# Token statistics batch by batch in four bank pairs, their sums accumulated by ACT, with separate banks for the first query transposes and the channel root ahead of a rounding

## The chip, the cores and the metric

The kernel runs as one program on all 8 cores of one Trainium2 chip. Each core computes four of the 32 batches and reads all frames, because the channel statistics are taken over every batch. The metric is the device time in microseconds of the slowest core. Engine names: PE is TensorE, ACT is ScalarE, DVE is VectorE, POOL is GpSimd, SP is SyncE.

## The reference

A frame convolution with batch normalisation, then an attention layer with low-rank query and key/value projections that are each layer-normalised, then a mixture of eight experts. What this case touches is the start of the attention: the layer norm of each token and the two layer norms behind the projections.

```python
def reference(x, ...):
    h = _L0_tok_ref(x, W, b, gamma, beta)          # relu(conv), normalised per channel over all batches
    h = h + _L0_attn_ref(_layernorm(h, axis=-1), ...)
    h = h + _L0_ffn_ref(_layernorm(h, axis=-1), ...)
    return h

def _reference_tuple_inner(x, W_dq, W_uq, W_qr, W_dkv, W_ukv, W_kr, W_o, q_ln_g, q_ln_b, kv_ln_g, kv_ln_b):
    cq = layernorm(x @ W_dq, q_ln_g, q_ln_b)       # 64 columns
    Q, Qr = cq @ W_uq, apply_rope(cq @ W_qr)
    ckv = layernorm(x @ W_dkv, kv_ln_g, kv_ln_b)   # 85 columns
    K, V = split(ckv @ W_ukv)
    Kr = apply_rope(x @ W_kr)
    scores = q @ k.T * scale                       # causal, 8 heads
    out = softmax(scores) @ v
    return out @ W_o.T
```

## The kernel before

A core holds four batches of 252 tokens (B = 4, T = 252); a tile is 126 tokens (TILE), two per batch. Features lie on partitions for the convolution and the projections, tokens on partitions for the statistics and the attention.

**Channel statistics.** PE convolves 16 chunks, ACT applies relu, DVE takes `bn_stats`. Behind the last chunk DVE aggregates (L732), ACT takes the root of the variance (L484, `vecs[:, 10:11]`), DVE turns it into a scale and a bias per channel (L743 to L749). Meanwhile PE multiplies the weights together in `fold()`, and ACT and DVE round the results into high and low parts: `stat_hi`/`stat_lo` (L480, L740) and `proj_hi`/`proj_lo` (L482, L956). In ACT's order the root stands behind the rounding of `proj_hi`.

**Normalised tokens.** `hs_hi` (ACT, L487) and `hs_lo` (DVE L952 for batch 0, POOL L413 for batches 1 to 3) are the high and low parts of the normalised tokens. `GROUPS = ((0, 1), (1, B))` sets these two groups. Products of split numbers are three matmuls each (`three`, L1080 to L1082).

**Token statistics.** `stat(g)` on PE multiplies each tile of the group by 278 columns (STAT_W: 128 centred features, 64 query columns, 85 key/value columns, 1 spare) into bank j for tile j. `square(g)` on ACT squares the whole group in one instruction (L492), `token_sums(g)` on DVE adds up the three column ranges (L757), `token_var(g)` makes three variances per token in four dependent steps (L764 to L768), `token_root(g)` on ACT (L497) and `token_rstd(g)` on DVE (L776, L703 to L705) give the inverse roots. Group 0 is batch 0, group 1 the other three, whose six tiles take banks 2 to 7.

**Projection and transposes.** `project(b)` on PE gives queries, keys and values in banks 0 and 1 (b = 1: 4 and 5). `scale(b)` on DVE applies the inverse roots (L791 to L805), POOL rotates (L382, L385), `slots_high(b)` (ACT, L507, L512) and `slots_low(b)` (DVE, L815) round into high and low parts, and `to_stack(b, k)` on PE transposes them (L1164), k = 0 and 1, both in banks TR and TR + 1, which are 0 and 1. ACT (L519) and DVE (L822) each move one of the two banks to `stack`. Then `score(b, k)` (L1188 to L1200) and DVE's maxima `neg_maximum` (L833) follow.

**The order** of each engine's queue is written out by hand; engines wait on semaphores. `keep_warm(n, bank)` issues n matmuls of 512 columns on the tile `idle` (L1111); their results are never read. The counts come from `WARM`. Around the change PE's queue is: the fold, 3 idle matmuls, `stat(0)`, `project(0)`, 8 idle, `stat(1)`, 8 idle, `to_stack(0, 0)`, `project(1)`, 5 idle, `to_stack(0, 1)`, 8 idle, then the loop that begins with `score(0, 0)`. ACT's is: `square(0)`, `token_root(0)`, `slots_high(0)`, `square(1)`, the two moves, `token_root(1)`, and a small Exp that brings the table load (L583). DVE's ends with the moves, `token_var(1)` and `token_rstd(1)` around them, then `scale(1)` and the maxima.

Of the kernel before, what the change touches and what calls it, by code (L numbers as in the profile page):

```python
# [6 lines left out]
F32 = mybir.dt.float32  # L7
F32R = mybir.dt.float32r
BF16 = mybir.dt.bfloat16
ALU = mybir.AluOpType  # L10
# [5 lines left out]
B = B_ALL // CORES  # L16
# [44 lines left out]
GROUPS = ((0, 1), (1, B))  # L61
WARM = (8, 5, 8, 5, 8, 3, 6, 8, 8, 4)
# [31 lines left out]
def build(nc, A, out):  # L94
    ctx = ExitStack()
    with ctx:
# [125 lines left out]

        TR = 0
# [37 lines left out]
        def group_tiles(g):  # L261

            return slice(2 * GROUPS[g][0], 2 * GROUPS[g][1])

# [44 lines left out]
        def _(pool):  # L309
# [95 lines left out]
            for k in range(2):  # L405
# [3 lines left out]
            pool.tensor_scalar(group(h, 1), group(relu_own, 1), vecs[:, 8:9], vecs[:, 9:10], ALU.mult, ALU.add)\  # L409
                .then_inc(s_normed1, 1)  # L410
            pool.wait_ge(s_normed1, 1)
            pool.wait_ge(s_hs_hi, 2)
            pool.tensor_tensor(group(hs_lo, 1), group(h, 1), group(hs_hi, 1).bitcast(F32), ALU.subtract)\  # L413
                .then_inc(s_hs_lo1, 1)
# [43 lines left out]
        def _(act):  # L458
# [21 lines left out]
            act.activation(stat_hi[:, :], bank(4, D, STAT_W), ACT.Identity).then_inc(s_fold_hi, 1)  # L480
            act.wait_ge(s_fold, 3)
            act.activation(proj_hi[:, :], bank(5, D, PROJ_W), ACT.Identity).then_inc(s_fold_hi, 1)  # L482
            act.wait_ge(s_bn, CONV_CH + 1)
            act.activation(vecs[:, 10:11], vecs[:, 3:4], ACT.Sqrt).then_inc(s_root, 1)  # L484
# [4 lines left out]
            def square(g):  # L489
                act.wait_ge(s_stat, g + 1)  # L490
                tiles = group_tiles(g)
                act.activation(squares[:, tiles, :], ps[0:TILE, tiles, 0:STAT_W], ACT.Square).then_inc(s_square, 1)  # L492

            def token_root(g):
                act.wait_ge(s_varis, g + 1)
                tiles = group_tiles(g)
                act.activation(sums[:, :, tiles], varis[:, :, tiles], ACT.Sqrt).then_inc(s_root, 1)  # L497
# [17 lines left out]
            def move_stack(b, k):  # L515
# [4 lines left out]
                               bank(TR, 2 * SLOT, 4 * TILE).rearrange("p (a b) -> p a b", a=4), ACT.Identity)\  # L520
# [53 lines left out]

            square(0)
            token_root(0)
            slots_high(0)
            square(1)
            move_stack(0, 0)
            move_stack(0, 1)  # L580
            token_root(1)

            act.activation(warm[:, 1:2], cell[0:TILE, 0:1], ACT.Exp)  # L583
            act.wait_ge(s_pick, 16)
# [106 lines left out]
        def _(dve):  # L691
# [60 lines left out]
            def token_sums(g):  # L752

                dve.wait_ge(s_square, g + 1)
                tiles = group_tiles(g)
# [810 lines left out]
```

## Time and profile before

| | us |
|---|---|
| median of the 2 runs shown (158.32 to 158.95) | 158.63 |
| the profiled execution | 158.61 |
| its span, slowest core (core 4; the cores 155.3 to 156.2) | 156.2 |
| PE busy (matmuls), 834 instructions | 141.9 |
| DVE busy, 240 instructions | 103.5 |
| ACT busy, 148 instructions | 87.4 |
| POOL busy, 100 instructions | 55.1 |
| idle matmuls L1111 | 23.1 |

Times in the trace count from the first instruction of the core. The span leaves out what lies around the first and the last instruction, 2.4 us here. A busy PE is not a PE at its peak, and some of its records can be missing. A row of the timeline gives the start, the length, the engine, the line of the kernel, the operation, the tiles out and in, their shape and the count; in brackets the time for which the engine had stood idle and what ended it. Neighbouring instructions of one engine overlap a little in it.

### The profile page before, as it was taken

How to read it: one execution, taken by the hardware profiler on the slowest of the kernel's cores; microseconds unless marked ns; L12 is line 12 of the kernel's file. 1: busy time of each engine (PE TensorE's matmuls, PEld its weight loads, DVE VectorE, ACT ScalarE, POOL GpSimd, SP SyncE). 2: the span in 40 equal slices, each digit the busy share in tenths (PEclk: the TensorE clock that was granted, in tenths of full speed). 3: DMA queues.
4: the chain of work that ended last, by engine and by line, in shares of the span. 5: the costliest groups of instructions: out<-in, count | busy, mean ns of one | idle time of the engine just before them, and what ended most of it. 6: DMA issues, size and time to landing. Idle time of an engine off the chain costs nothing.

```text
span 155.9 us, 2402 instructions; the slowest of 8 cores (155.3 to 156.2 us)
## 1 busy us (share of the span) xinstructions
PE 143.1 (92%) x834; PEld 96.8 (62%) x840; DVE 103.4 (66%) x240; ACT 87.4 (56%) x148; POOL 55.1 (35%) x100
## 2 busy tenths in 40 slices
PE   6897999889998999899899669999999999999991
PEld 1342456557665577668466448688668878788840
DVE  4005877667789658689564632845778976899921
ACT  3133964523456226647436653988479899697200
POOL 7203605365519839334205721000202505274000
PEclk9999999999999999999999999999999999999999
DMA  4999996000000000000000000000000000010001
GB/s 141 192 285 309 332 317 257 0 4 4 0 0 2 4 2 0 0 6 0 2 4 1 1 0 0 6 0 0 0 0 0 4 0 0 0 68 0 0 0 66
DMA packets 2547, 7.83 MB, mean 50 GB/s; under 512 B 444, under 2 KB 1240, under 8 KB 2280
## 3 DMA queue, kind: packets, MB, share of 16 engines
q1 hardware_dynamic: 2392, 7.62, 16.4%
q8 instruction: 6, 0.10, 0.2%
q10 hardware_dynamic: 144, 0.07, 0.2%
q14 instruction: 5, 0.04, 0.1%
HBM read 7.14 MB, written 0.52 MB: 49 GB/s over the span
## 4 chain that ended last, share of the span: by engine, by line
PE 75%; DMA 8%; DVE 8%; ACT 3%; issue 3%; SPq 1%; POOL 1%; DVEq 0%; POOLq 0%
PE ps L1080 11%; PE ps L1082 10%; PE ps L1081 10%; DMA frames<-in_frames_dram 8%; PE ps L1111 7%; PE ps L1123 5%; PE ps L1358 4%; PE ps L1164 3%; PE ps L1328 2%; DVE neg_max L833 2%; PE ps L1248 2%; PE ps L1197 2%; DVE stack L822 2%; ACT p L536 1%; PE ps L1272 1%
## 5 line engine op out<-in xcount | busy, mean ns | idle before, releaser
L1111 PE MATMUL ps<-idle 128*128 128x512 bf16 x82 | 23.8, 408 | 1.6 <-DVE idle L707 1.3
L1018 DVE TENSOR_TENSOR act_f<-act_f,ps 128x1008 f32<-128x1008 f32 x16 | 18.9, 1201 | 7.7 <-PE ps L1328 7.7
L639 ACT ACTIVATE act_f<-ps,ffn_pack 128x504 f32<-128x504 f32 x32 | 19.7, 688 | 2.3 <-PE ps L1082 2.3
L833 DVE TENSOR_REDUCE neg_max<-ps 126x2 f32<-126x504 f32 (+1 forms) x24 | 15.2, 676 | 3.8 <-PE ps L1200 3.2
L451 POOL TENSOR_TENSOR act_lo<-act_f,act_hi 128x1008 fp32r<-128x1008 f32 x4 | 11.0, 2738 | 19.1 <-ACT act_hi L648 19.1
L1123 PE MATMUL ps<-frames,conv_in 128*128 128x504 f32 x32 | 16.1, 639 | 1.7 <-DMA frames<-in_frames_dram 1.0
L1111 PEld LDWEIGHTS ps<-idle 128*128 128x128 bf16 x88 | 8.4, 105 | 11.0 <-issue 4.4
L536 ACT ACTIVATE p<-ps 126x504 f32<-126x504 f32 x24 | 13.0, 586 | 3.6 <-PE ps L1221 2.7
L648 ACT ACTIVATE act_hi<-act_f 128x1008 fp32r<-128x1008 f32 x12 | 12.5, 1050 | 3.5 <-DVE act_f L1018 2.7
L1080 PE MATMUL ps<-xh,w_hi 128*128 128x504 f32 x32 | 12.9, 405 | 0.0
L1082 PE MATMUL ps<-xh,w_lo 128*128 128x504 f32 x32 | 12.5, 391 | 0.0
L1081 PE MATMUL ps<-xl,w_hi 128*128 128x504 f32 x32 | 12.5, 390 | 0.0
L469 ACT ACTIVATE relu_other<-ps,conv_in 128x504 f32<-128x504 f32 x14 | 9.3, 678 | 5.1 <-PE ps L1123 3.3
L1123 PEld LDWEIGHTS ps<-frames,conv_in 128*128 128x128 f32 x32 | 6.3, 207 | 8.7 <-issue 4.2
L723 DVE BATCH_NORM_STATS2 bn<-relu_other 128x6 f32<-128x504 f32 x14 | 8.9, 674 | 1.6 <-ACT relu_other L469 1.6
L1024 DVE TENSOR_TENSOR act_lo<-act_f,act_hi 128x1008 fp32r<-128x1008 f32 x8 | 9.6, 1203 | 0.2 <-ACT act_hi L648 0.2
L395 POOL TENSOR_TENSOR held<-held 1x1 f32<-1x1 f32 x12 | 2.2, 183 | 20.7 <-ACT p L536 20.6
L1080 PE MATMUL ps<-act_hi,w_hi 128*128 128x504 f32 x24 | 9.4, 392 | 0.0
L1082 PE MATMUL ps<-act_hi,w_lo 128*128 128x504 f32 x24 | 9.4, 391 | 0.0
L1081 PE MATMUL ps<-act_lo,w_hi 128*128 128x504 f32 x24 | 9.4, 391 | 0.0
L1164 PE MATMUL ps<-eye_r,slots 126*128 126x126 f32 x64 | 9.2, 284 | 0.1
L397 POOL TENSOR_SCALAR_AFFINE_SELECT p<-p 126x504 f32<-126x504 f32 (+1 forms) x12 | 9.2, 768 | 0.0
(230 smaller groups left out, 297.4 us busy)
## 6 DMA issues: line engine op xcount, KB each, us to landing
frames<-in_frames_dram SPq DMA_DIRECT2D x3, 768.0 KB, 12.4
w_raw<-in_we_dram SPq DMA_DIRECT2D x1, 1024.0 KB, 16.5
w<-in_we_dram SPq DMA_DIRECT2D x1, 1024.0 KB, 18.3
frames<-in_frames_dram SPq DMA_DIRECT2D x1, 704.0 KB, 16.8
frames<-in_frames_dram SPq DMA_DIRECT2D x2, 256.0 KB, 3.8
frames<-in_frames_dram SPq DMA_DIRECT2D x1, 512.0 KB, 7.1
pack<-in_pack_dram SPq DMA_DIRECT2D x1, 493.0 KB, 10.6
out_dram<-total SPq DMA_DIRECT2D x1, 252.0 KB, 2.1
```

Source lines behind the costliest of these rows:

```text
L451: pool.tensor_tensor(act_lo[n % ACTS][:, :, :], act_f[n % ACTS][:, :, :], act_hi[k % HIGHS][:, :, :].bitcast(F32), ALU.subtract).then_inc( ...
L536: act.activation(dst, src, ACT.Exp, scale=SCALE).then_inc(s_exp, 1)
L639: act.activation(act_f[p][:, half, :], bank(UP + 2 * (n % 2) + half, D, CH), ACT.Gelu, bias=be1[:, 2 * e + half:2 * e + half + 1]).then_in ...
L648: act.activation(act_hi[k % HIGHS][:, :, :], act_f[n % ACTS][:, :, :], ACT.Identity)\
L833: V.tensor_reduce(dst, src, AX.X, ALU.max, negate=True).then_inc(s_max, 1)
L1018: V.tensor_tensor(both, both, share, ALU.mult).then_inc(s_weighed, 1)
L1080: mm(dst, w_hi, x_hi, start=first, stop=False)
L1081: mm(dst, w_hi, x_lo, start=False, stop=False)
L1082: return mm(dst, w_lo, x_hi, start=False, stop=last)
L1111: mm(bank(k, 128, 512), idle[:, 0:128], idle[:, :], start=True, stop=True)
L1123: mm(bank(c % 4, D, CH), conv_w, chunk(frames, c), start=True, stop=True).then_inc(s_conv, 1)
L1164: last = mm(bank(TR + t, D, TILE, j * TILE), src, eye_r[:, :], start=True, stop=True)
```

## The change

`GROUPS` becomes three groups for the roundings of the tokens: batch 0, batch 1, batches 2 and 3. POOL does two normalisations and two low parts in place of one each. The statistics now go batch by batch: `stat(b)` puts the two tiles of batch b into a bank pair of its own (banks 0, 4, 2 and 6 and the next). For batch 0 the squares and DVE's sums stay. For batches 1 to 3 ACT squares each tile in three pieces (128, 64 and 85 columns), each with an accumulated sum (`accum_out`) into `sums`; DVE's second `token_sums` is gone. Variances and roots of batches 1 to 3 are still taken together. The variance has one dependent step less. `to_stack(0, 1)` uses banks 6 and 7 instead of 0 and 1. The channel root stands ahead of the rounding of `proj_hi` in ACT's queue. In the queues, `square(1)` comes ahead of `token_root(0)`, `square(2)` and `square(3)` ahead of `slots_high(0)`, and the Exp with its table load ahead of the two moves; on DVE, `token_var(1)` comes ahead of `slots_low(0)`. PE's idle matmuls between the fold and `score(0, 0)` go from 3 + 8 + 8 + 5 + 8 to 7 + 2, and two later runs of 5 become 6.

```diff
@@ -58,8 +58,8 @@
...
 WIDE = 256
-GROUPS = ((0, 1), (1, B))
-WARM = (8, 5, 8, 5, 8, 3, 6, 8, 8, 4)
+GROUPS = ((0, 1), (1, 2), (2, B))
+WARM = (2, 7, 2, 6, 8, 0, 6, 8, 8, 4)
 PREPARED = 10
@@ -220,6 +220,7 @@
...
 
+        STAT = (0, 4, 2, 6)
         TR = 0
@@ -258,9 +259,13 @@
...
 
-        def group_tiles(g):
-
-            return slice(2 * GROUPS[g][0], 2 * GROUPS[g][1])
+        def later_tiles(g):
+
+            return slice(2, 2 * B) if g else slice(0, 2)
+
+        def stack_bank(b, k):
+
+            return M0 if (b, k) == (0, 1) else TR
@@ -406,12 +411,14 @@
...
             pool.wait_ge(s_bn, CONV_CH + 2)
-            pool.tensor_scalar(group(h, 1), group(relu_own, 1), vecs[:, 8:9], vecs[:, 9:10], ALU.mult, ALU.add)\
-                .then_inc(s_normed1, 1)
-            pool.wait_ge(s_normed1, 1)
-            pool.wait_ge(s_hs_hi, 2)
-            pool.tensor_tensor(group(hs_lo, 1), group(h, 1), group(hs_hi, 1).bitcast(F32), ALU.subtract)\
-                .then_inc(s_hs_lo1, 1)
+            for g in (1, 2):
+                pool.tensor_scalar(group(h, g), group(relu_own, g), vecs[:, 8:9], vecs[:, 9:10], ALU.mult, ALU.add)\
+                    .then_inc(s_normed1, 1)
+            for g in (1, 2):
+                pool.wait_ge(s_normed1, g)
+                pool.wait_ge(s_hs_hi, g + 1)
+                pool.tensor_tensor(group(hs_lo, g), group(h, g), group(hs_hi, g).bitcast(F32), ALU.subtract)\
+                    .then_inc(s_hs_lo1, 1)
             split_weights(2)
@@ -478,22 +485,29 @@
...
             act.activation(stat_hi[:, :], bank(4, D, STAT_W), ACT.Identity).then_inc(s_fold_hi, 1)
+            act.wait_ge(s_bn, CONV_CH + 1)
+            act.activation(vecs[:, 10:11], vecs[:, 3:4], ACT.Sqrt).then_inc(s_root, 1)
             act.wait_ge(s_fold, 3)
             act.activation(proj_hi[:, :], bank(5, D, PROJ_W), ACT.Identity).then_inc(s_fold_hi, 1)
-            act.wait_ge(s_bn, CONV_CH + 1)
-            act.activation(vecs[:, 10:11], vecs[:, 3:4], ACT.Sqrt).then_inc(s_root, 1)
             act.wait_ge(s_bn, CONV_CH + 2)
...
                                bias=vecs[:, 9:10]).then_inc(s_hs_hi, 1)
-            def square(g):
-                act.wait_ge(s_stat, g + 1)
-                tiles = group_tiles(g)
-                act.activation(squares[:, tiles, :], ps[0:TILE, tiles, 0:STAT_W], ACT.Square).then_inc(s_square, 1)
+            def square(b):
+                act.wait_ge(s_stat, b + 1)
+                if b == 0:
+                    act.activation(squares[:, 0:2, :], ps[0:TILE, 0:2, 0:STAT_W], ACT.Square).then_inc(s_square, 1)
+                    return
+                for t in range(2):
+                    tile = 2 * b + t
+                    for k, (at, n) in enumerate(((0, D), (D, Q_PROJ), (D + Q_PROJ, KV_PROJ))):
+                        last = act.activation(squares[:, tile, at:at + n], bank(STAT[b] + t, TILE, n, at), ACT.Square,
+                                              accum_out=sums[:, k, tile:tile + 1])
+                last.then_inc(s_square, 1)
 
...
                 act.wait_ge(s_varis, g + 1)
-                tiles = group_tiles(g)
+                tiles = later_tiles(g)
                 act.activation(sums[:, :, tiles], varis[:, :, tiles], ACT.Sqrt).then_inc(s_root, 1)
@@ -517,7 +531,7 @@
...
                 act.activation(stack[b % 3][:, 1 - k, :, 0:TILE],
-                               bank(TR, 2 * SLOT, 4 * TILE).rearrange("p (a b) -> p a b", a=4), ACT.Identity)\
+                               bank(stack_bank(b, k), 2 * SLOT, 4 * TILE).rearrange("p (a b) -> p a b", a=4), ACT.Identity)\
                     .then_inc(s_tr_act, 1)
@@ -573,14 +587,16 @@
...
             square(0)
+            square(1)
             token_root(0)
+            square(2)
+            square(3)
             slots_high(0)
-            square(1)
+            token_root(1)
+
+            act.activation(warm[:, 1:2], cell[0:TILE, 0:1], ACT.Exp)
             move_stack(0, 0)
             move_stack(0, 1)
-            token_root(1)
-
-            act.activation(warm[:, 1:2], cell[0:TILE, 0:1], ACT.Exp)
             act.wait_ge(s_pick, 16)
@@ -749,30 +765,35 @@
...
 
-            def token_sums(g):
-
-                dve.wait_ge(s_square, g + 1)
-                tiles = group_tiles(g)
+            def token_sums():
+
+                dve.wait_ge(s_square, 1)
                 for k, (at, n) in enumerate(((0, D), (D, Q_PROJ), (D + Q_PROJ, KV_PROJ))):
-                    V.tensor_reduce(sums[:, k, tiles], squares[:, tiles, at:at + n], AX.X, ALU.add).then_inc(s_prep, 1)
+                    V.tensor_reduce(sums[:, k, 0:2], squares[:, 0:2, at:at + n], AX.X, ALU.add).then_inc(s_prep, 1)
                 count[s_prep] += 3
+                dve.wait_ge(s_prep, count[s_prep])
 
             def token_var(g):
-                dve.wait_ge(s_prep, count[s_prep])
-                tiles = group_tiles(g)
+                if g == 1:
+                    dve.wait_ge(s_square, B)
+                tiles = later_tiles(g)
                 v, w, x = varis[:, :, tiles], rwork[:, :, tiles], sums[:, :, tiles]
-                link(V.tensor_scalar(v[:, 0, :], x[:, 0, :], 1.0 / D, EPS, ALU.mult, ALU.add))
-                link(V.tensor_scalar(w[:, 0, :], v[:, 0, :], EPS, None, ALU.mult))
-                link(V.scalar_tensor_tensor(v[:, 1, :], x[:, 1, :], 1.0 / Q_PROJ, w[:, 0, :],
-                                            op0=ALU.mult, op1=ALU.add))
+                V.tensor_scalar(w[:, 0, :], x[:, 0, :], EPS / D, EPS * EPS, ALU.mult, ALU.add).then_inc(s_prep, 1)
+                V.tensor_scalar(v[:, 0, :], x[:, 0, :], 1.0 / D, EPS, ALU.mult, ALU.add).then_inc(s_prep, 1)
+                count[s_prep] += 2
+                dve.wait_ge(s_prep, count[s_prep] - 1)
+                V.scalar_tensor_tensor(v[:, 1, :], x[:, 1, :], 1.0 / Q_PROJ, w[:, 0, :], op0=ALU.mult, op1=ALU.add)\
+                    .then_inc(s_prep, 1)
+                count[s_prep] += 1
                 V.scalar_tensor_tensor(v[:, 2, :], x[:, 2, :], 1.0 / KV_PROJ, w[:, 0, :],
...
                 dve.wait_ge(s_varis, g + 1)
+                dve.wait_ge(s_prep, count[s_prep])
                 dve.wait_ge(s_root, g + 2)
-                tiles = group_tiles(g)
+                tiles = later_tiles(g)
                 link(V.reciprocal(rstd[:, :, tiles], sums[:, :, tiles]))
@@ -820,7 +841,7 @@
...
                 V.tensor_copy(stack[b % 3][:, 1 - k, :, TILE:],
-                              bank(TR + 1, 2 * SLOT, 4 * TILE).rearrange("p (a b) -> p a b", a=4)).then_inc(s_tr_dve, 1)
+                              bank(stack_bank(b, k) + 1, 2 * SLOT, 4 * TILE).rearrange("p (a b) -> p a b", a=4)).then_inc(s_tr_dve, 1)
@@ -957,16 +978,15 @@
...
             V.tensor_copy(v_bias[:, :], bank(7, D, 1, 300)).then_inc(s_fold_lo, 1)
-            token_sums(0)
+            token_sums()
             token_var(0)
...
             scale(0)
+            token_var(1)
             slots_low(0)
-            token_sums(1)
+            token_rstd(1)
             move_stack(0, 0)
-            token_var(1)
             move_stack(0, 1)
-            token_rstd(1)
             for i in range(B - 1):
@@ -1127,14 +1147,17 @@
...
             keep_warm(WARM[5], M0)
-            def stat(g):
-
-                pe.wait_ge((s_hs_lo, s_hs_lo1)[g], 1)
-                pe.wait_ge(s_fold_lo, 4 if g == 0 else 7)
-                tiles = group_tiles(g)
-                for j in range(tiles.start, tiles.stop):
-                    t = slice(j * TILE, (j + 1) * TILE)
-                    last = three(bank(j, TILE, STAT_W), hs_hi[:, t], hs_lo[:, t], stat_hi[:, :], stat_lo[:, :])
+            def stat(b):
+
+                if b == 0:
+                    pe.wait_ge(s_hs_lo, 1)
+                    pe.wait_ge(s_fold_lo, 4)
+                else:
+                    pe.wait_ge(s_hs_lo1, min(b, 2))
+                    pe.wait_ge(s_fold_lo, 7)
+                for j in range(2):
+                    t = slice((2 * b + j) * TILE, (2 * b + j + 1) * TILE)
+                    last = three(bank(STAT[b] + j, TILE, STAT_W), hs_hi[:, t], hs_lo[:, t], stat_hi[:, :], stat_lo[:, :])
                 last.then_inc(s_stat, 1)
@@ -1157,11 +1180,14 @@
...
                 pe.wait_ge(s_v, b + 1)
+                if (b, k) == (0, 1):
+                    pe.wait_ge(s_square, B)
                 for t in range(2):
-                    wait(pe, (s_tr_act, s_tr_dve)[t], 2 * b + k)
+                    if (b, k) != (0, 1):
+                        wait(pe, (s_tr_act, s_tr_dve)[t], 2 * b + k)
                     for j in range(4):
                         src = slots[b % 2][:, t, 1 - k, 2 * j:2 * j + 2, :].rearrange("p h d -> p (h d)")
-                        last = mm(bank(TR + t, D, TILE, j * TILE), src, eye_r[:, :], start=True, stop=True)
+                        last = mm(bank(stack_bank(b, k) + t, D, TILE, j * TILE), src, eye_r[:, :], start=True, stop=True)
                     last.then_inc(s_tr, 1)
@@ -1361,17 +1387,17 @@
...
             stat(0)
+            stat(1)
             project(0)
-            keep_warm(WARM[0], M1)
-            stat(1)
-            pe.wait_ge(s_v, 1)
-            keep_warm(WARM[7], TR)
+            stat(2)
+            stat(3)
+            project(1)
+            pe.wait_ge(s_square, 3)
+            keep_warm(WARM[1], S)
             to_stack(0, 0)
-            project(1)
-            keep_warm(WARM[1], M1)
             to_stack(0, 1)
             pe.wait_ge(s_masks, 16)
-            keep_warm(WARM[2], M1)
+            keep_warm(WARM[2], S)
             for i in range(B - 1):
...
                 score(i, 0)
```

## Rows read from the trace of the kernel before

**Rows 1.** The chain that ended last: start us, us, what.

```profile
34.44 1.74 PE ps L1111 x8
...
38.61 1.67 PE ps L1111 x7
...
49.09 0.50 PE ps L1197 x3
...
51.23 1.10 PE ps L1111 x5
...
53.55 0.86 PE ps L1164 x8
```

**Rows 2.** The timeline of ACT: start us, us, instruction.

```profile
27.91 0.54 ACT L482 ACTIVATE proj_hi<-ps 128x448 fp32r<-128x448 f32 x1 [2.09 <-PE ps L1097]
28.35 0.19 ACT L484 ACTIVATE vecs<-vecs 128x1 f32<-128x1 f32 x1
...
32.27 0.63 ACT L492 ACTIVATE squares<-ps 126x556 f32<-126x556 f32 x1 [1.08 <-PE ps L1082]
34.99 0.21 ACT L497 ACTIVATE sums<-varis 126x6 f32<-126x6 f32 x1 [2.09 <-DVE varis L768]
38.08 0.69 ACT L507 ACTIVATE slots<-x_tok 126x576 fp32r<-126x576 f32 x1 [2.87 <-DVE x_tok L800]
38.67 0.77 ACT L512 ACTIVATE slots<-x_tok 126x288 fp32r<-126x288 f32 x2
39.33 1.54 ACT L492 ACTIVATE squares<-ps 126x1668 f32<-126x1668 f32 x1
...
44.69 1.28 ACT L583 ACT_TABLE_LOAD   x1
```

**Rows 3.** The timeline of DVE.

```profile
26.97 0.44 DVE L740 TENSOR_TENSOR stat_lo<-ps,stat_hi 128x278 fp32r<-128x278 f32 x1
28.58 0.16 DVE L743 RECIPROCAL vecs<-vecs 128x1 f32<-128x1 f32 x1 [1.17 <-ACT vecs L484]
...
30.39 0.73 DVE L952 TENSOR_TENSOR hs_lo<-h,hs_hi 128x252 fp32r<-128x252 f32 x1 [0.29 <-ACT hs_hi L487]
...
31.94 0.14 DVE L959 COPY v_bias<-ps 128x1 f32<-128x1 f32 x1
...
33.82 0.54 DVE L764 TENSOR_SCALAR varis<-sums 126x2 f32<-126x2 f32 x1
...
36.42 0.22 DVE L791 TENSOR_TENSOR rope<-ps,rstd 126x64 f32<-126x64 f32 x1 [0.32 <-DVE rstd L705]
...
38.80 1.19 DVE L815 TENSOR_TENSOR slots<-x_tok,slots 126x288 fp32r<-126x288 f32 x2 [0.48 <-ACT slots L507]
...
44.42 0.68 DVE L822 CAST stack<-ps 128x504 fp32r<-128x504 f32 x1 [0.24 <-PE ps L1164]
...
45.95 0.23 DVE L791 TENSOR_TENSOR rope<-ps,rstd 126x64 f32<-126x64 f32 x1
```

**Rows 4.** The timeline of PE and, last, its weight loads.

```profile
9.46 1.96 PE L1123 MATMUL ps<-frames,conv_in 128*128 128x504 f32 x4 [1.59 <-DMA frames<-in_frames_dram]
...
29.74 0.38 PE L1106 MATMUL ps<-pack 85*128 85x1 f32 x2
...
31.22 0.36 PE L1080 MATMUL ps<-stat_hi,hs_hi 128*126 128x278 f32 x1 [0.43 <-issue]
...
43.16 1.08 PEld L1164 LDWEIGHTS ps<-eye_r,slots 126*128 126x128 f32 x8
```

**Rows 5.** The timeline of POOL.

```profile
31.34 1.83 POOL L413 TENSOR_TENSOR hs_lo<-h,hs_hi 128x756 fp32r<-128x756 f32 x1 [0.48 <-ACT hs_hi L487]
...
46.57 0.46 POOL L382 TENSOR_TENSOR rope<-rope,token_pack 126x128 f32<-126x128 f32 x1 [4.84 <-DVE rope L795]
```

**Rows 6.** Busy time by stretch: PE, PEld, DVE, ACT, POOL, then clock, DMA.

```profile
8.00:12.00 4.00, 2.48 (x7) 0.96 (x7) 0.00 (x0) 1.23 (x2) 0.00 (x0) 1.00 0.97 299
...
30.00:33.00 3.00, 1.85 (x12) 1.04 (x11) 1.85 (x6) 1.82 (x3) 2.52 (x2) 1.00 0.00 0
```

## The prediction

> **What bounds the kernel now.** I read the cores first (all eight within 0.9 us, so I follow one, core 4, whose span is 156.2 us), then the chain of waits that ended last between 30 and 55 us, since the diff touches only that stretch, and then the timelines of ACT, DVE, PE and POOL there. The profiled execution took 158.61 us, 2.4 us more than the span, and the median of the runs shown is 158.63: the same, so I add span differences to 158.61.
>
> The chain shows long stretches in which PE runs matmuls on `idle` [rows 1]. By the code there are four such runs between the first statistics and the first score (8, 8, 5 and 8 of them, two of which stand in the rows, one record short); they fill time in which PE has nothing to multiply. Behind them is a ring of short operations: PE statistics, ACT squares, DVE sums, variance, root, scaling, rounding, PE transposes, move. Two places hold it up. ACT computes the channel root at 28.35, behind the rounding of `proj_hi` that waited for PE until 27.91 [rows 2], and DVE's reciprocal stands until 28.58 though it was free at 27.41 [rows 3]. And batches 1 to 3 are one group: 18 statistics matmuls, one square of 1.54 us, sums, and the last transposes only at 43.16 (their first weights) [rows 4]. From there DVE sets the pace: the move of the stack at 44.42, the root correction, and `scale(1)` at 45.95 [rows 3], whose end lets the first maxima run. So 45.95 is the milestone; I ask when `scale(1)` starts after the change, and whether what follows it shifts along.
>
> **The root ahead of the rounding.** Its input is ready just before L740, so the root (0.19) runs from about 27.0 to 27.2 and DVE's reciprocal is next after L740, at 27.41 instead of 28.58: 1.17 earlier. The rounding (0.54) still starts at 27.91 and ends as the scale is ready (29.65 - 1.17 = 28.48), so it costs nothing. `hs_lo` of batch 0 ends at 30.39 + 0.73 - 1.17 = 29.95 instead of 31.12, and PE follows 0.10 later, as before (31.12 to 31.22): 30.05. PE's fold issues its last matmul at 29.74 [rows 4], the second of a pair spaced 0.24, so it is free at 29.98 only because the three idle matmuls behind it are gone. If they stayed they would take 0.66 and put the start at 30.7.
>
> **Statistics by batch.** Batch 0: from the first matmul to ACT's square is 32.27 - 31.22 = 1.05, so the square runs from 31.10 to 31.73. `stat(1)` needs the counter that L959 raises last. The three evictions that end with L959 were over 0.96 after `hs_lo` (31.94 + 0.14 against 31.12) and start now when L1106 has ended (29.74 + 0.38 = 30.12), with some 0.1 for a start from rest: they end at 31.19 and `stat(1)` starts at 31.25, its square at 32.30. POOL's `hs_lo` for the other batches took 1.83 for 756 columns [rows 5]; cut in 252 and 504 it is some 0.6 and 1.2, from 29.75 (when ACT's second rounding is done) to 31.8, ahead of its users at 31.25 and 33.55. PE continues without a stop: six statistics matmuls are spaced 0.13 (18 of them between 34.44 + 1.74 and 38.5 [rows 1]), so a start from rest costs 1.05 - 6 x 0.13 = 0.27. `project(0)` took 34.44 - 32.90 = 1.54 from the end of the square, 1.28 without that start. `stat(1)` is issued by 32.27, `project(0)` by 33.55, `stat(2)` and `stat(3)` by 35.2, `project(1)` by 36.5.
>
> **The squares on ACT.** One square of 556 columns took 0.63 and one column 0.19: 0.79 ns per column, so 128, 64 and 85 columns cost 0.29, 0.24 and 0.26. Neighbours overlap by 0.10 (38.08 + 0.69 against 38.67) [rows 2]. Six per batch: 2 x 0.79 - 6 x 0.10 = 0.98 without the price of giving out a sum. No row shows an accumulator. Bounds: nothing (the sum comes out with the last column), 0.10 for one more one-column instruction that overlaps, 0.20 for one that does not, 0.29 if the square ahead of it also loses its overlap. I take 0.10, since every neighbouring pair of rows 2 overlaps: 1.58 per batch. The Trainium skill, VectorE: DVE Perf Modes, section Two Vector instructions with no wait between them, says that on VectorE an operation with an accumulator output is two instructions, the main one and a read; no row of this trace shows it for ACT, and by it the zero end is the wrong one, while the three others stay.
>
> Batch 1: 32.30 to 33.88. The root of batch 0 was ready 2.72 after its square started (34.99 - 32.27); one dependent step of some 0.20 (0.16 for an operation on few columns, as L743, and its hand-over) is taken out of the variance, so it is ready at 31.10 + 2.52 = 33.62. It now stands behind `square(1)`: 33.88. Scaling starts 1.43 later as before (36.42 - 34.99), at 35.31, and what `slots_high(0)` needs is there 3.09 after the root (38.08 - 34.99): 36.97. But ACT does `square(2)` first, from PE's 33.55 + 1.05 = 34.60 to 36.18, and `square(3)` to 37.76. So `slots_high(0)` starts at 37.76: 0.32 earlier than before only, and 0.8 of that wait is ACT's queue.
>
> **From there to the milestone.** DVE has `token_var(1)` in front of `slots_low(0)`. It waits for `square(3)` and holds four short operations, 0.6 in all, and up to 0.38 more if POOL is in the way as at L764 (0.54 against 0.16). `slots_low(0)` could start 0.72 after ACT (38.80 - 38.08), at 38.48; I put it at 38.65. Its two took 1.19, to 39.84. PE, idle since its 7 matmuls of 0.22 ended at 38.0, does both query and key transposes back to back: the first from 39.90, the second 0.86 later (the eight at 53.55 [rows 1]) from 40.76, since it has banks of its own. The move on DVE starts 1.26 behind that (44.42 - 43.16), at 42.02. The root of batches 1 to 3 (ACT 39.0, DVE 39.8 to 40.7) fits ahead of it; before, it lay behind it. `scale(1)` starts 0.60 behind the move (the 0.68 of that row less the overlap): 42.62, against 45.95. Gain 3.33.
>
> The table load for the exponential (1.28) comes ahead of the moves: ACT is free of it at about 40.7, its second move is ready at 41.6, so it is hidden by 0.9. If it were not, it would first eat the 0.5 by which the first scores (42.7 to 43.9) are ahead of the end of `scale(1)` at 44.4.
>
> **What follows.** The rest of the kernel is reached through `scale(1)` and the maxima, so it shifts. Transfers were over by 30 us [rows 6]; POOL stood 4.84 before `rotate(1)` [rows 5] and still stands 4.84 - 3.33 + 1.11 = 2.6, since its splits follow `scale(0)`, 1.11 earlier. One thing is added: WARM[3] is 6, not 5. After `score(0, 0)` the extra matmul falls in an idle gap; ahead of `score(0, 2)` it lies on the chain at 51.23, 1.10 for 5: plus 0.22. Sum: 158.61 - 3.33 + 0.22 = 155.50.
>
> **Rivals.** (a) The sum comes free. `square(3)` ends at 36.56, and `slots_high(0)` at 33.62 + 3.09 = 36.71, 1.05 earlier: 154.45. Against it: some instruction has to write 126 sums. (b) Giving out the sum is not overlapped. At 0.20, `square(1)` ends at 34.48, the root at 34.69, `square(3)` at 39.05, 1.29 late: 156.8. At 0.29, `square(3)` ends at 40.67, 2.91 late: 158.4. For it: a read has to wait until the last column has passed. (c) The gain is taken back later by something that does not shift (POOL's splits, say): I find no such wait, and put it at half the gain, 157.1. (d) Slower: PE's clock. PE now stands still from 38.0 to 39.9, 1.9 us, where before the gaps were filled. The longest wait so far, 1.59 us ahead of 9.46 [rows 4], came in a stretch with PE busy 2.48 of 4.00 us and was granted 1.00 throughout [rows 6], that is 2.4 GHz. At 1.2 GHz the 16 transposes would take 1.7 more, which leaves 157.2; if it lasted through the PE-paced part of the chain from 49.09 to 54.41 as well, 5.3 more: 162.5. It decides only if more than 3.1 us are lost so. The Trainium skill, TensorE: Matmul & The Clock Gate, Part 1, says that an array that has been idle is put at half rate; by that rule alone (d) is what idle matmuls taken out would bring, while the row above shows a gap nearly as long without it.
>
> **Numbers.** Overlapped read 0.50 (155.5, own range 154.8 to 156.2), (a) 0.15, (b) 0.20, (c) 0.10, (d) 0.05. A measurement of this kernel can tell about 2%, or 3.2 us, from no change; the bound for faster is 155.45, almost on my forecast. Somewhat over half of the first case and all of (a) lie below it: 0.43; slower by over 2% is (d) in its long form: 0.05; the rest 0.52. Range 154.3 to 157.3: it leaves out the better edge of (a), the worse half of (b), and (d).
>
> **What would show it.** Reciprocal L743 at 27.4; `stat(0)` at 30.05; six squares of a batch in 1.6 us; `slots_high(0)` at 37.8, right behind the squares; first stack transposes at 39.9; `scale(1)` at 42.6; granted clock 1.00. The forecast is wrong if a batch of squares takes over 2 us or under 1.2, if the granted clock falls in 38 to 46, or if the distance from `scale(1)` to the end is not 110.5 (156.2 - 45.95 + 0.22) us.

## The result, and the profile after

The changed kernel takes 158.24 us (median of 41 runs, 157.12 to 159.38), the kernel before 158.91 (40 runs): ratio 0.9954, interval 0.9938 to 0.9970. It is faster by 0.5%, where 155.5 had been forecast, and outside the range of 154.3 to 157.3. Now and then an execution of either kernel is slower as a whole; ratios and counts of cores here leave such executions out.

The first view, as before, is that of the cores.

```profile
core 0: 155.6 us, clock 0.975
core 1: 155.0 us, clock 0.978
core 2: 153.8 us, clock 0.989
...
core 5: 156.5 us, clock 0.966
```

Before, all cores stood at 0.999 or 1.000 and within 0.9 us of one another. Now they are 2.7 us apart, and the cores with the lower clock have the longer spans, by and large. Over 39 runs of the changed kernel, 45 of 312 cores show a mean clock of 0.995 or more; their spans average 152.6 us, the others' 155.3. I call a core below 0.995 fallen. Every run has at least five of them, and the metric takes the slowest of eight.

Where the clock is low, busy time by stretch shows on core 5 (columns as in [rows 6]):

```profile
36.00:38.00 2.00, 1.74 (x9) 0.61 (x7) 1.85 (x7) 2.00 (x13) 1.84 (x5) 1.00 0.02 4
38.00:40.00 2.00, 0.41 (x4) 0.45 (x5) 1.93 (x7) 1.96 (x5) 1.84 (x4) 1.00 0.00 0
40.00:42.00 2.00, 2.00 (x12) 2.00 (x11) 1.44 (x3) 0.60 (x2) 0.55 (x1) 0.51 0.00 0
42.00:44.00 2.00, 2.00 (x10) 1.14 (x9) 1.16 (x5) 0.58 (x1) 0.00 (x0) 0.50 0.00 0
...
48.00:50.00 2.00, 2.00 (x10) 1.15 (x9) 0.48 (x1) 0.00 (x0) 1.84 (x7) 0.50 0.00 0
50.00:52.00 2.00, 2.00 (x14) 1.51 (x13) 1.43 (x3) 0.59 (x1) 1.72 (x3) 0.93 0.00 0
```

PE is busy 0.41 of 2.00 us from 38 to 40, and from 40 to 50 its clock stands at 0.50, that is 1.2 GHz. Core 5 is the worst of the eight: on cores 2 and 7 the clock is low from about 42 to 46 only. The timeline of PE on the same core shows what comes before the fall and what it costs:

```profile
36.05 1.68 PE L1131 MATMUL ps<-idle 128*128 128x512 bf16 x7
39.59 3.22 PE L1190 MATMUL ps<-eye_r,slots 126*128 126x126 f32 x16 [1.85 <-issue]
42.60 1.08 PE L1131 MATMUL ps<-idle 128*128 128x512 bf16 x2
43.67 1.11 PE L1214 MATMUL ps<-stack 64*126 64x126 f32 x8
...
45.60 2.77 PE L1131 MATMUL ps<-idle 128*128 128x512 bf16 x6
48.30 0.79 PE L1223 MATMUL ps<-stack 64*126 64x256 f32 x4
```

The wait of 1.85 us is the one that the prediction had placed between 38.0 and 39.9. The 16 transposes behind it take 3.22 us, and the six idle matmuls 2.77: at 2.4 GHz they would be 1.97 and 1.46 (the run with the wait filled, below). Those six were to lie in an idle gap; at half clock they hold up `score(0, 1)` themselves. DVE, behind PE, shows how near the rest of the forecast came.

```profile
25.98 0.59 DVE L748 BATCH_NORM_AGGREGATE bn_mv<-bn 128x2 f32<-128x96 f32 x1
...
27.09 0.15 DVE L759 RECIPROCAL vecs<-vecs 128x1 f32<-128x1 f32 x1
...
37.14 0.66 DVE L781 TENSOR_SCALAR rwork<-sums 126x6 f32<-126x6 f32 x1
...
38.14 1.34 DVE L836 TENSOR_TENSOR slots<-x_tok,slots 126x288 fp32r<-126x288 f32 x2
...
43.44 0.21 DVE L812 TENSOR_TENSOR rope<-ps,rstd 126x64 f32<-126x64 f32 x1
```

The cores reach the aggregation at different times, since the frames' transfers differ, so I read everything from it. On core 4 of the kernel before it is this row:

```profile
26.22 0.59 DVE L732 BATCH_NORM_AGGREGATE bn_mv<-bn 128x2 f32<-128x96 f32 x1
```

In what follows "to scale(1)" is the time from the start of the aggregation to the first operation of `scale(1)`, and "to the end" the time from there to the end of the span. Before, they were 19.7 and 110.2 to 110.7 on every core (45.95 of [rows 3], less 26.22: 19.73 on core 4). The forecast was 42.62 - 26.22 = 16.40 and 110.5. Now they are 16.2 to 17.5 and 111.7 to 113.4: 2.2 to 3.5 us gained up to the milestone, and 1 to 3 lost behind it.

And ACT, where each square has a second instruction:

```profile
32.25 0.28 ACT L504 ACTIVATE squares<-ps 126x128 f32<-126x128 f32 x1 [0.82 <-PE ps L1102]
32.42 0.20 ACT L504 ACTIVATION_READ_ACCUMULATOR squares<-ps 126x1 f32 x1
32.52 0.22 ACT L504 ACTIVATE squares<-ps 126x64 f32<-126x64 f32 x1
...
33.59 0.24 ACT L511 ACTIVATE sums<-varis 126x6 f32<-126x6 f32 x1
...
36.92 0.77 ACT L521 ACTIVATE slots<-x_tok 126x576 fp32r<-126x576 f32 x1
```

A read of the accumulator lasts 0.20, and the next square starts 0.10 behind the read's start. That is the value the prediction took. The Trainium skill (VectorE: DVE Perf Modes, Two Vector instructions with no wait between them) states for VectorE that an operation with an accumulator output is two instructions, the main one and a read; this trace shows the same on ACT.

### The profile page after: what moved, and what is told of

It is laid out like the page before. It is cut to its first block, busy times and chain, and to the rows that moved or that the text cites. A ratio compares the mean times of both kernels' runs of the same rounds, so it can differ in the third digit from the quotient of the medians.

```text
span 156.5 us, 2404 instructions; the slowest of 8 cores (153.8 to 156.5 us)
## 1 busy us (share of the span) xinstructions
PE 143.7 (92%) x819; PEld 97.5 (62%) x819; DVE 102.8 (66%) x237; ACT 90.7 (58%) x184; POOL 55.7 (36%) x102
## 4 chain that ended last, share of the span: by engine, by line
PE 73%; DMA 8%; DVE 7%; ACT 5%; issue 3%; SPq 1%; POOL 1%; DVEq 0%; POOLq 0%
PE ps L1100 10%; PE ps L1102 9%; PE ps L1101 9%; DMA frames<-in_frames_dram 8%; PE ps L1131 7%; PE ps L1143 5%; PE ps L1190 4%; PE ps L1384 4%; PE ps L1354 2%; PE ps L1274 2%; PE ps L1214 2%; PE ps L1217 2%; PE ps L1223 2%; ACT squares L504 2%; PE ps L1226 1%
## 5 line engine op out<-in xcount | busy, mean ns | idle before, releaser
L1038 DVE TENSOR_TENSOR act_f<-act_f,ps 128x1008 f32<-128x1008 f32 x16 | 18.9, 1201 | 7.7 <-PE ps L1354 7.7
L1131 PE MATMUL ps<-idle 128*128 128x512 bf16 x67 | 22.3, 451 | 1.3 <-DVE idle L723 1.3
L655 ACT ACTIVATE act_f<-ps,ffn_pack 128x504 f32<-128x504 f32 x32 | 19.7, 689 | 2.3 <-PE ps L1102 2.3
L1143 PE MATMUL ps<-frames,conv_in 128*128 128x504 f32 x32 | 16.2, 641 | 1.9 <-DMA conv_in<-in_conv_in_dram 1.2
L1131 PEld LDWEIGHTS ps<-idle 128*128 128x128 bf16 x67 | 7.0, 114 | 9.9 <-issue 5.8
L1190 PE MATMUL ps<-eye_r,slots 126*128 126x126 f32 x64 | 10.3, 311 | 1.9 <-issue 1.8
L1190 PEld LDWEIGHTS ps<-eye_r,slots 126*128 126x128 f32 x64 | 9.3, 219 | 3.2 <-issue 2.8
L533 ACT ACTIVATE stack<-ps 128x504 fp32r<-128x504 f32 x8 | 4.7, 593 | 8.5 <-PE ps L1190 8.5
```

The costliest lines, as they stand in the source:

```text
L655: act.activation(act_f[p][:, half, :], bank(UP + 2 * (n % 2) + half, D, CH), ACT.Gelu, bias=be1[:, 2 * e + half:2 * e + half + 1]).then_in ...
L1038: V.tensor_tensor(both, both, share, ALU.mult).then_inc(s_weighed, 1)
L1131: mm(bank(k, 128, 512), idle[:, 0:128], idle[:, :], start=True, stop=True)
L1143: mm(bank(c % 4, D, CH), conv_w, chunk(frames, c), start=True, stop=True).then_inc(s_conv, 1)
L1190: last = mm(bank(stack_bank(b, k) + t, D, TILE, j * TILE), src, eye_r[:, :], start=True, stop=True)
```

## The experiments

**The wait filled.** In e1 WARM[1] is 14, in e2 it is 10.

```diff
-WARM = (2, 7, 2, 6, 8, 0, 6, 8, 8, 4)
+WARM = (2, 14, 2, 6, 8, 0, 6, 8, 8, 4)
```

> The changed kernel with 14 idle matmuls instead of 7 ahead of the first stack transposes, so that PE's wait of 1.85 us (37.7 to 39.6) shrinks to some 0.35. Theory (the idle wait lowers PE's clock to 1.2 GHz from 40 to 50, and this eats the gain): granted clock 1.00 on every core in 38 to 50, the 16 transposes in about 1.9 us instead of up to 3.2, span of every core about 152.5, time 155.0 to 155.6. Rival A (the clock falls because of the denser ACT and DVE work, whatever PE does in the wait): clock still about 0.975, time 158.2. Rival B (the clock is low but not on the path, the gain is lost at a wait further on): clock 1.00, time still 157.5 or more.

> The changed kernel with 10 idle matmuls instead of 7 in the same place: the wait shrinks to about 1.2 us, less than the 1.59 us that the kernel before had at 8 to 9.5 us without a lower clock. Theory: the length of the wait decides, so the clock stays at 1.00 on most or all cores and the time is 155.0 to 156.5. If any wait of this kind lowers the clock: 0.975 and 158.

e1: 155.26 us (155.12 to 155.56), ratio 0.9818 (0.9788 to 0.9847). Nothing but idle matmuls was added, and 30 of 32 cores show a clock of 0.995 or more. The timeline of PE on core 5 of e1, then two rows of its DVE:

```profile
35.38 3.19 PE L1131 MATMUL ps<-idle 128*128 128x512 bf16 x14
38.91 1.97 PE L1190 MATMUL ps<-eye_r,slots 126*128 126x126 f32 x16 [0.34 <-issue]
40.73 0.61 PE L1131 MATMUL ps<-idle 128*128 128x512 bf16 x2
41.75 0.65 PE L1214 MATMUL ps<-stack 64*126 64x126 f32 x8 [0.42 <-DVE stack L843]
...
42.81 1.46 PE L1131 MATMUL ps<-idle 128*128 128x512 bf16 x6
```

```profile
25.31 0.59 DVE L748 BATCH_NORM_AGGREGATE bn_mv<-bn 128x2 f32<-128x96 f32 x1
...
41.52 0.21 DVE L812 TENSOR_TENSOR rope<-ps,rstd 126x64 f32<-126x64 f32 x1
```

The transposes take 1.97, `scale(1)` comes 16.21 us behind the aggregation on most cores, and the end 110.4 to 110.8 behind that. That is the forecast sum, within 0.3 us at each part and in the time. Rivals A and B fall. The medians of the changed kernel and e1 are 3.0 us apart, and so are the mean spans of the slowest cores (156.25 and 153.22); by the two ratios it would be 2.2, as the kernel before itself took 158.91 in the first rounds and 158.29 in e1's.

e2, with a wait of 1.19 us, takes 156.85 (156.53 to 157.34), ratio 0.9920 (0.9891 to 0.9948), between its two expectations. PE on core 2:

```profile
39.85 1.97 PE L1190 MATMUL ps<-eye_r,slots 126*128 126x126 f32 x16 [1.19 <-issue]
```

On the profiled execution three cores fell (0.976, 0.964, 0.989) and ended 111.6 to 113.0 behind `scale(1)`, five did not and ended 110.5 to 111.0 behind it; over its five runs 21 of 40 cores fell. (Core 2, at 0.964, had fallen in the stage that waits for frames as well.) So a wait of 1.2 us in this stretch can be enough, though one of 1.59 had left the clock alone in another.

**The wait alone, in the kernel before.** The eight idle matmuls ahead of `to_stack(0, 0)` go, and two of the eight ahead of `stat(1)`.

```diff
-WARM = (8, 5, 8, 5, 8, 3, 6, 8, 8, 4)
+WARM = (6, 5, 8, 5, 8, 3, 6, 0, 8, 4)
```

> The kernel before with the wait made and nothing else: the 8 idle matmuls ahead of to_stack(0, 0) are gone and those ahead of stat(1) are 6 instead of 8, so that PE stands from about 38.1 to 40.1. The needed work is not delayed. Theory: the clock falls to 1.2 GHz from about 40 on, on most cores (mean 0.97), and the transposes, the projection, the idle matmuls and the transposes behind it take some 4 us more by the second move: 161 to 166. Rival A (not the wait): clock 1.00, time 158.9, the same.

160.84 us (159.04 to 162.23), ratio 1.013 (1.0063 to 1.0197). The wait is 2.15 to 2.22 us on all cores; on core 2:

```profile
40.16 1.93 PE L1164 MATMUL ps<-eye_r,slots 126*128 126x126 f32 x8 [2.16 <-DVE slots L815]
```

The profiled execution was the slowest of the four. Three of its cores kept their clock (0.996 to 0.998) and reached `scale(1)` at 19.86, as before within 0.13; five fell (0.978 to 0.989) and reached it at 21.4 to 23.1. In the other three runs 15 of 24 cores fell. The mechanism is shown without any other part of the change, in direction. The median stays just under the 161 expected as the least; a mean clock of 0.97 on most cores had been expected.

**The early root alone, in the kernel before,** with the three idle matmuls behind the fold gone, as in the change (WARM[5] 0 instead of 3).

```diff
-            act.wait_ge(s_fold, 3)
-            act.activation(proj_hi[:, :], bank(5, D, PROJ_W), ACT.Identity).then_inc(s_fold_hi, 1)
             act.wait_ge(s_bn, CONV_CH + 1)
             act.activation(vecs[:, 10:11], vecs[:, 3:4], ACT.Sqrt).then_inc(s_root, 1)
+            act.wait_ge(s_fold, 3)
+            act.activation(proj_hi[:, :], bank(5, D, PROJ_W), ACT.Identity).then_inc(s_fold_hi, 1)
```

> The kernel before with two parts of the change alone: the channel root ahead of the rounding of proj_hi, and the three idle matmuls behind the fold gone. Theory: reciprocal 1.17 earlier, stat(0) 1.1 earlier, the whole rest shifts with it, clock 1.00: 157.7 to 157.9. If the shift is lost at the evictions that stat and project wait for: 158.3 or more.

The times, 156.66 to 159.5 us, give no verdict. The trace shows the shift: `scale(1)` at 18.5 to 18.9 instead of 19.73, 0.8 to 1.3 earlier where 1.1 was expected, and 110.2 to 110.7 to the end as before.

**Each part undone, on the kernel of e1.** e5 squares a batch in one instruction and lets DVE add up; it also needs DVE's order and the idle counts to follow, so it is not the accumulation alone to the letter. e6 returns to the old banks, e8 to the late root, with the three idle matmuls behind the fold.

```diff
+                act.activation(squares[:, 2 * b:2 * b + 2, :], ps[0:TILE, STAT[b]:STAT[b] + 2, 0:STAT_W], ACT.Square)\
+                    .then_inc(s_square, 1)
...
+            slots_low(0)
+            token_sums(1)
             token_var(1)
```

> Undoes the accumulation alone, on the changed kernel with the wait filled: batches 1 to 3 are squared by one instruction per batch (0.63 us instead of 1.6 with six squares and six reads), and DVE adds them up (2.0 us) behind slots_low(0), ahead of their variance. Idle matmuls 11 and 16 fill PE's waits. Theory (ACT's longer squares cost little, since slots_high(0) waits for the rotation anyway, and DVE is the busier engine): scale(1) 1.2 to 1.6 us later than with the accumulation, 156.3 to 157.0. Rival (the twelve reads on ACT's queue are what costs): slots_high(0) 1 us earlier and the time at or under 155.3.

```diff
-            return M0 if (b, k) == (0, 1) else TR
+            return TR
```

> Undoes the own banks alone, on the changed kernel with the wait filled: to_stack(0, 1) goes to banks 0 and 1 again and waits for the moves out of them. Theory: its second half waits for DVE's first move (0.68), so the second move and scale(1) come 0.7 to 0.9 later: 155.9 to 156.2. Rival (the move of the second transposes is hidden behind the root correction): 155.3.

> Undoes the early root alone, on the changed kernel with the wait filled: the root stands behind the rounding of proj_hi again, with the three idle matmuls behind the fold. Theory: reciprocal 1.2 later, hs_lo ends 1.2 later, the three evictions and stat(1) 0.9 later, and all behind them: 155.9 to 156.4. Rival (stat(1) waited for the evictions, not for the root): 155.3.

| run | us | ratio (interval) | to scale(1), cores at full clock |
|---|---|---|---|
| e1 | 155.26 | 0.9818 (0.9788 to 0.9847) | 16.21 |
| e5, DVE sums | 156.29 | 0.9864 (0.9832 to 0.9896) | 17.3 to 17.6 |
| e6, old banks | 157.56 | 0.9939 (0.9912 to 0.9965) | 16.87 |
| e8, late root | 156.01 | 0.9859 (0.9815 to 0.9902) | 17.01 |

So in place the accumulation is worth 1.1 to 1.4 us up to the milestone, the early root 0.80, the own banks 0.66. If these add up, 0.7 to 1.0 of the 3.52 is left (statistics by batch, the order, fewer idle matmuls); it was not divided further. The times of e5 and e8 came out as expected, within 0.1. e6 came out 1.4 us later than expected, and its clock fell on five of the eight cores (46 of 88 over its runs). Its longest waits in that stretch are these, on core 7:

```profile
38.96 1.08 PE L1188 MATMUL ps<-eye_r,slots 126*128 126x126 f32 x8 [0.32 <-issue]
...
40.37 1.24 PE L1188 MATMUL ps<-eye_r,slots 126*128 126x126 f32 x8 [0.33 <-ACT stack L533]
...
42.48 0.65 PE L1212 MATMUL ps<-stack 64*126 64x126 f32 x8 [0.42 <-DVE stack L843]
```

So a single long wait isn't needed. Busy time by stretch on the same core:

```profile
40.00:42.00 2.00, 1.67 (x11) 1.14 (x10) 1.21 (x3) 0.82 (x2) 0.00 (x0) 1.00 0.00 0
42.00:44.00 2.00, 1.58 (x12) 1.03 (x12) 2.00 (x9) 0.07 (x1) 1.07 (x3) 0.76 0.00 0
44.00:46.00 2.00, 2.00 (x6) 0.71 (x5) 2.00 (x5) 2.00 (x4) 1.84 (x4) 0.50 0.00 0
```

e12 adds one idle matmul to each of three waits of that stretch (WARM 15, 3 and 7 in place of 14, 2 and 6), and leaves the six ahead of `score(0, 2)`.

> The old banks again (run e6), whose clock fell on five cores though no wait was over 0.43 us; now with one more idle matmul in each of three of its waits. Theory (the clock goes by all the waits of the stretch together, not by one of a given length): granted clock 1.00 on nearly all cores and 155.8 to 156.2, 0.7 above the changed kernel with the wait filled. Rival (the transposes through two banks only do it): clock as before, 157.5.

155.75 us (155.28 to 155.83), ratio 0.9834 (0.9800 to 0.9867), clock 0.997 to 1.000 (31 of 32 cores at 0.995 or more), `scale(1)` at 16.87 as in e6. Three idle matmuls more, and 1.8 us less: it is the waits, not the transposes through two banks.

**The long wait kept, the short ones filled.** e14 has WARM 7, 4 and 8 in those places.

> The changed kernel with its wait of 1.85 us left as it is (7 idle matmuls), but the short waits behind it filled: 4 instead of 2 behind the transposes and 8 instead of 6 behind score(0, 0). Theory A (the one long wait is enough for the fall): clock 0.975 on most cores as in the changed kernel, 158.0 to 158.5. Theory B (the waits of the stretch count together): clock 1.00 on some cores or all, 155.3 to 157.

157.48 us (156.96 to 172.41), ratio 0.9961 (0.9944 to 0.9978): between what A and B expected, and by the ratio no faster than the changed kernel (0.9954). 26 of 80 cores have a clock of 0.995 or more, against 45 of 312 in the changed kernel. The long wait is enough by itself on most cores. That the short ones behind it add to it on some is what the counts suggest; the time doesn't show it.

**Another order, and fewer idle matmuls.** e7 puts `slots_low(0)` ahead of `token_var(1)`, with 12 idle matmuls in the long wait and WARM[3] back at 5.

```diff
-            token_var(1)
             slots_low(0)
+            token_var(1)
```

> The changed kernel with the wait filled (12 idle matmuls, sized to end with slots_low), slots_low(0) ahead of token_var(1) on DVE, and WARM[3] back at 5. Theory: slots_low(0) starts 0.7 instead of 1.2 behind slots_high(0), so the transposes come 0.5 earlier, and the idle matmul on the path gives 0.22: 154.4 to 154.9 with the clock at 1.00. Rival (the variance put later holds up the root, the table load and ACT's first move by as much): 155.0 to 155.3.

157.19 us, ratio 0.9917 (0.9888 to 0.9947), above the numbers of both the theory and the rival. `scale(1)` comes at 16.94 on most cores, later than in e1: the theory falls, and the rival's mechanism is what the trace shows. The variance comes later, with it ACT's root, and behind that the table load stands ahead of ACT's two moves, so that PE waits for them. ACT and then PE, core 1:

```profile
40.05 1.28 ACT L597 ACT_TABLE_LOAD   x1
...
41.46 1.05 ACT L533 ACTIVATE stack<-ps 128x504 fp32r<-128x504 f32 x2
```

```profile
42.61 0.94 PE L1214 MATMUL ps<-stack 64*126 64x126 f32 x8 [1.40 <-ACT stack L533]
```

The rest of the time is the clock again: it fell on five cores of eight (41 of 56 over the runs), behind waits of 0.6 and 1.4 us. On the cores whose clock stayed, `scale(1)` to the end was 110.2 to 110.4, about 0.2 less than in e1, as one idle matmul fewer should give. e9 has e1's order, 3 and 7 idle matmuls in the short waits, and ahead of `score(0, 2)` 1 instead of 6:

```diff
                 else:
-                    keep_warm(WARM[3], M1)
+                    keep_warm(1, M1)
```

> The changed kernel with the wait filled (14), one more idle matmul in each of the two short waits around score(0, 0), and 1 instead of 6 ahead of score(0, 2), where they stand on the chain. Theory: up to scale(1) as with 14 alone (16.2 us from the aggregation), and from there to the end 109.4 instead of 110.5, since five idle matmuls of 0.21 leave the path: 154.0 to 154.5. Rival (score(0, 2) then waits for DVE's maxima, or the clock falls for want of them): 155.0 or more.

153.39 us (153.22 to 153.57), ratio 0.9690 (0.9662 to 0.9719): 16.2 and 109.4 to 109.9, clock 0.994 or more. It beats both kernels, and lies 0.6 below the range expected. Idle matmuls cost time where they stand on the chain (five fewer, 0.8 on the cores' way to the end), and save it where they fill a wait (seven more, 3.0 between the medians). The time fell by 1.9 from e1 to e9, which is more than those 0.8; the rest is not explained by any run.

**POOL out of DVE's way.** The first operation of the variance took 0.66 and `slots_low(0)` 1.34, while POOL split weights. e10 puts the splits 2 to 5 behind `rotate(1)`, with 10 idle matmuls in the long wait; e11 has e9's idle matmuls behind it too.

```diff
-            split_weights(2)
             pool.wait_ge(s_token, 16)
             rotate(0)
-            for k in range(3, 6):
-                split_weights(k)
             rotate(1)
-            for k in range(6, W_PIECES):
+            for k in range(2, W_PIECES):
                 split_weights(k)
```

> The changed kernel with POOL's weight splits 2 to 5 put behind rotate(1), so that POOL is quiet while DVE makes variances and slots_low(0), and 10 idle matmuls instead of 14, sized to the shorter wait. Theory (DVE and POOL hold each other up: the first operation of the variance took 0.66 instead of 0.16, slots_low(0) 1.34 instead of 0.82): scale(1) 0.8 to 1.1 earlier than with 14 alone, 15.1 to 15.4 from the aggregation: 154.1 to 154.6. Rival (those lengths have another cause, or the splits come too late for what needs them): 155.3 or more.

> Both of the above together. Theory: the gains add, 152.9 to 153.6. Rival (the clock falls, now that more idle matmuls are gone): 154.5 or more with a clock under 0.99.

Both reach `scale(1)` at 15.27 on most cores, 0.94 earlier than e1, as expected. But e10 takes 155.82 (ratio 0.9847, 0.9819 to 0.9876) and e11 157.41 (0.9962, 0.9930 to 0.9993), where the rivals had them. POOL comes late to the next rotation, ACT to the slots behind it, and PE waits: 0.8 to 1.0 us in e10, 1.85 in e11. Behind that wait the clock falls again, in e10 on one core of eight, in e11 on all of them, for 3 to 10 us. POOL and then PE, core 5 of e11:

```profile
53.78 0.46 POOL L387 TENSOR_TENSOR rope<-rope,token_pack 126x128 f32<-126x128 f32 x1
```

```profile
56.88 1.30 PE L1187 MATMUL ps<-eye_r,slots 126*128 126x126 f32 x8 [1.84 <-ACT slots L523]
```

e13 puts the second weights' first three splits behind `rotate(2)` as well, and has 11 idle matmuls in the long wait:

> Run e11 again, but with the second weights' splits 0 to 2 put behind rotate(2), so that POOL reaches that rotation in time, and 11 idle matmuls in the long wait. Theory (e11 was lost to one wait of 1.84 us at 57, because POOL came to rotate(2) 2 us late, and the clock fell behind it): no such wait, clock 1.00, 15.3 from the aggregation to scale(1) and 109.4 to 109.8 from there: 152.4 to 153.0. Rival (something else of the quieter POOL costs it): over 153.4.

152.95 us (152.55 to 153.28), ratio 0.9675 (0.9651 to 0.9699), the fastest of all: 15.27 and 109.6 to 110.1, clock 0.997 or more, no wait of PE at 57. POOL reaches that rotation 25.8 us behind the aggregation, in e11 28.5. On core 5 the rotation, then the variance and `slots_low(0)`:

```profile
51.50 0.46 POOL L387 TENSOR_TENSOR rope<-rope,token_pack 126x128 f32<-126x128 f32 x1 [0.70 <-DVE rope L811]
```

```profile
36.83 0.17 DVE L776 TENSOR_SCALAR rwork<-sums 126x6 f32<-126x6 f32 x1 [0.18 <-ACT squares L499]
...
37.41 0.83 DVE L831 TENSOR_TENSOR slots<-x_tok,slots 126x288 fp32r<-126x288 f32 x2
```

## Why the prediction was wrong

**The failed step is rival (d): the sum has nothing for PE's clock, and (d) was given 0.05.** The prediction placed the wait (1.9 us, 1.85 measured), named what it could do, and then kept the clock at 1.00, on the ground that a wait of 1.59 us had left it there in the stage that waits for frames [rows 4, 6]. The runs show the clock at 0.50 behind the wait on all eight traced cores and a mean clock below 0.995 on 267 of 312, and with the wait filled the forecast time (e1). That row was not a freak of its stage: over all the profiled executions 45 waits of 1.0 to 1.84 us for frames left the clock at 1.00, and the three longer ones (2.05, 2.28 and 2.67) brought it down. It didn't carry over to this stretch: e2 shows falls after 1.19, and e6 with none over 0.43. Why the two stretches differ stays open. Nor does the length settle it for a core: three of eight stayed up after 2.2 us in e3, 26 of 80 after 1.85 in e14. The outcome differs from core to core and from run to run, and with eight cores the slowest is all but sure to be hit. The Trainium skill's rule that the prediction set beside that row (TensorE: Matmul & The Clock Gate, Part 1: an idle array is put at half rate) agrees in direction with the 0.50 here.

**Its price was bounded rightly, but not its form.** A fallen core lost 2.6 us on average (155.26 less 152.62), between the 1.7 for the transposes alone and the 7.0 for the long form, and the median lost 3.0 against e1. On core 5 the transposes took 1.25 more, not 1.7, and the idle matmuls behind them 1.31 more, which the short form left out. A time of 158 was between two cases, where the prediction had none: it treated (d) as either short, at 157.2, or as slower by 2%. Its whole 0.05 went to the long form, and its range is said to leave (d) out though 157.2 lies inside.

**The rest held, with one size off.** Two of the prediction's own three signs of being wrong came true, the clock and the distance from `scale(1)` to the end (111.7 to 113.4). From the aggregation, forecast and measured on core 5: reciprocal 1.19 and 1.11; `stat(0)` 3.83 and 3.76; `stat(1)` 5.03 and 5.21; first stack transposes 13.68 and 13.61. `scale(1)` 16.40 and, at full clock, 16.2. A batch of squares took 1.34, not 1.58, from its start to the start of what is behind it (32.25 to 33.59): the read puts the next square off by the 0.10 assumed, but the squares themselves take less, as the read starts before they end (0.17 behind the start of one of 0.28). `slots_high(0)` came 0.6 us sooner than forecast (10.94 for 11.54), and the stretch beside POOL's splits took most of that back: `slots_low(0)` 1.34 for 1.19, the variance's first operation 0.66. Rivals (a), (b) and (c) are out: the sum is not free, a read doesn't put the next square off by 0.20, and in e1 nothing behind `scale(1)` took the gain back.

**The short extra idle matmul** was priced at 0.22 on the chain. e7's cores agree with it (110.2 to 110.4 against 110.4 to 110.8), and e9 shows five at about 0.8 together.

## What to carry to other kernels

When a change shortens the work between idle matmuls, list PE's waits afterwards and fill them to within a few tenths of the needed work, but not past it, as an idle matmul on the chain costs its own 0.2 us. A wait that costs nothing on the path can cost 3 us behind it. Don't take a wait that did no harm in one stage as proof for another. Judge such a kernel by the clock and span of all its cores: with eight cores and the slowest counting, an event that misses one core in seven still sets the time. And count what stands in POOL's queue ahead of each rotation before moving its side work: 0.9 us won on DVE was lost again until the queue was right.

## What the runs showed of the hardware

The clock also falls in the stage that waits for transfers. On core 0 of e1 PE stood 2.67 us for the frames, and the matmuls behind ran slow; PE's timeline and two stretches:

```profile
10.41 2.85 PE L1143 MATMUL ps<-frames,conv_in 128*128 128x504 f32 x4 [2.67 <-DMA frames<-in_frames_dram]
```

```profile
8.00:12.00 4.00, 1.59 (x3) 0.83 (x4) 0.00 (x0) 0.38 (x1) 0.00 (x0) 0.92 0.94 295
12.00:16.00 4.00, 4.00 (x8) 1.56 (x7) 2.51 (x6) 1.60 (x3) 1.67 (x5) 0.66 1.02 348
```

That core ended at 153.5, the others at 151.9 to 152.9. The same happened behind waits of 2.28 us (core 2 of e2) and 2.05 (core 5 of e4), and behind none of the 45 from 1.0 to 1.84.

DVE and POOL hold each other up: with POOL quiet (e13), the operation on `rwork` took 0.17 instead of 0.66 and `slots_low(0)` 0.83 instead of 1.34, and beside `slots_low(0)` POOL's two split operations took 0.96 and 0.62 on core 5 of the changed kernel, where their neighbours took 0.73 and 0.40.

An accumulated square on ACT brings one read of 0.20, half of it hidden.
